# Expert tiles from the thirteenth on: loaded as 32x32 blocks and turned by VectorE, where TensorE transposed every tile

## The chip, the cores and the metric

The kernel runs on one core of one Trainium2 chip. The metric is the device time of one execution in microseconds (us). Three runs of the kernel before gave a median of 213.78 us (213.53 to 215.19).

## The reference, cut to what matters

The input holds 2 batches of 1024 tokens with 128 channels. First comes an attention-like mixer over the tokens of each batch, then a mixture of experts with a top-2 choice. The mixer's result is added to `x`; the part that this change touches is the second:

```python
gate_logits = xf @ Wg + bg                      # xf: layer-normed tokens, 2048 x 128
top_w, top_i = jax.lax.top_k(gate_logits, 2)
w_dense = ...                                   # softmax weights of the 2 chosen of 8 experts
for e in range(8):
    h = jax.nn.gelu(xf @ W1[e] + b1[e], approximate=False)   # 128 -> 512
    out = out + w_dense[:, e:e + 1] * (h @ W2[e] + b2[e])    # 512 -> 128
```

All of it is in float32.

## The kernel before, in words

Each engine has a program of its own, written out in order; semaphores tie them together. Nothing reorders the work: an instruction that waits holds everything behind it on its engine.

**Routing.** For each batch the kernel normalises the tokens, finds the two experts of each token and scatters a row for each choice to a scratch array in DRAM (`xs0_dram`, `xs1_dram`), so that rows of one expert lie together. GpSimd (POOL) does this by indirect DMAs (L436). A batch takes at most TB = 23 tiles of 128 rows; both make G = 46 tiles. A row is 128 channels and then one column (batch 0: where the result goes) or three (batch 1: also the weight and the token's number).

**Expert steps.** 48 steps `p` follow. In step `p`:

- SyncE (SP) has loaded tile `g` as 128 rows of 129 or 131 floats into `xs_sb` (L330), which lies in the memory of `qk_hi`; the trace writes it `qk_hi`. There are 30 such buffers.
- TensorE (PE) runs `hidden(p)` (L693), then `tokens(p + 2)`, the transpose of tile p + 2 (L593), then `outputs(p - 1)` (L702). A float32 product is two passes, so `hidden` and `outputs` are 8 matmul records each.
- ScalarE (ACT) runs four GELUs on `hidden(p)` (L867) and copies the transposed tile from PSUM into `xt_sb` (L860).
- VectorE (DVE) adds the bias to the result of tile p - 2 (`add_bias`, L1201), copies the first weights of the expert of tile p + 2 (`first_weights`, L1124), and does what `within` gives it. `outputs(g)` waits for `add_bias(g - 2)`.
- POOL scatters each tile's result to `ys0_dram` or `ys1_dram` (L442).

**The end of a batch.** When all results of batch 0 have been scattered, SP loads them back in four quarters (`load_results(0)`, L337). In steps 37 to 44 DVE combines them (`combine_first`, L1213 and L1215; the trace writes the tile `negz`); the first of these waits for the first quarter. PE then transposes each quarter (L667) and DVE adds it to `x` (L1206). Batch 1 is loaded back after the expert steps, and its last four tiles go through `spread` (L682) rather than through DRAM. PE adds it up at L670.

**Order on SP.** SP's program is: all tile loads of batch 0 (after its rows have been scattered), all tile loads of batch 1 (after its own), `load_results(0)`, one half of the output, `load_results(1)`, the rest of the output.

Of the kernel before, what the change touches and what calls it, by code (L numbers as in the profile page):

```python
# [13 lines left out]
P = 128  # L14
# [4 lines left out]
def metaformer_block(  # L19
# [24 lines left out]
    G = B * TB  # L44
    RING = 4
    QUARTERS = 4
    ROWS = 30
    RESULTS = 16
    LOOK = 4
    LAST = 4  # L50
# [7 lines left out]
    with ExitStack() as ctx:  # L58
        def sb(name, shape, dt=F32):
            return ctx.enter_context(nc.sbuf_tensor(name, shape, dt))  # L60
# [70 lines left out]

        w1_sb = sb("w1_sb", [P, E, H + HT])
        w1_now = sb("w1_now", [P, RING, H + HT])
        xt_sb = sb("xt_sb", [P, 2, P])
        w2_sb = sb("w2_sb", [P, E, HT, C])
        b2_sb = sb("b2_sb", [P, E, C])

# [1 line left out]
        rstd0, rvar0 = (seeds[:, k * N:(k + 1) * N].rearrange("p (h n) -> p h n", n=HALF) for k in range(2))  # L139
        xf_rows = seeds[:, :].rearrange("p (k t c) -> p k t c", k=TOP, c=C + 3)  # L140
        DST, WEIGHT, TOKEN = C, C + 1, C + 2
        xs_sb = qk_hi.bitcast(F32)[:, :, :, :].rearrange("p b w n -> p (b w n)")[:, 0:ROWS * (C + 3)].rearrange("p (r c) -> p r c", c=C + 3)
        one_hot = qk_lo[:, :, :, :].rearrange("p b w n -> p (b w) n")
        ys_sb = s_rows[:, 0:RESULTS * C // N, :].rearrange("p k n -> p (k n)").rearrange("p (r c) -> p r c", c=C)

# [43 lines left out]
        dst_set, xf_copied, pads_zeroed, pads_set = (  # L189
            sem("dst_set"), sem("xf_copied"), sem("pads_zeroed"), sem("pads_set"))  # L190
        y_in = [[sem(f"y{b}_in{q}") for q in range(QUARTERS)] for b in range(B)]
        xs_in = [sem(f"xs_in{r}") for r in range(ROWS)]
        ys_out = [sem(f"ys_out{r}") for r in range(RESULTS)]
        xs_tr, xt_done, hid_mm, gelu_done = (
            sem("xs_tr"), sem("xt_done"), sem("hid_mm"), sem("gelu_done"))
# [56 lines left out]
        def token_bank(g):  # L252

            return ps_h[:, g, 0:P] if g < 2 else ps_x


        def mixed(b, q):
            return b * QUARTERS + q + 1
# [42 lines left out]
        @block.sync  # L301
        def _(sp):
            for u in range(N_X):
                sp.dma_start(x_sb[:, u // 2, cols(u % 2)], x[u // 2, :, cols(u % 2)]).then_inc(x_in[u], 16)
                if u == 1:
                    sp.dma_start(conv_wt_sb[:, :], conv_wt).then_inc(conv_in, 16)

            sp.wait_ge(pads_set, 2)
            for xs_dram, width in ((xs0_dram, C + 1), (xs1_dram, C + 3)):
                for pad, (at, to) in zip(pads, PADS):  # L310
                    sp.dma_start(xs_dram[at * P:to * P, :].rearrange("(g p) c -> p g c", p=P), pad[:, :, 0:width]).then_inc(pads_in, 16)

            sp.dma_start(w1_sb[:, :, 0:H], w1.rearrange("e c h -> c e h")).then_inc(w1_in, 16)
            sp.dma_start(w1_sb[:, :, H:], b1t).then_inc(b_in, 16)
            sp.dma_start(w2_sb[:, :, :, :].rearrange("p e t c -> p e (t c)"), w2.rearrange("e p t c -> p e (t c)")).then_inc(w2_in, 16)
            sp.dma_start(b2_sb[:, :, :].rearrange("p e n -> p (e n)"),
                         b2.rearrange("e n -> (e n)").partition_broadcast(P)).then_inc(b_in, 16)

            sp.wait_ge(zeros_set, 1)
            sp.dma_start(ys1_dram[0:TOP * N, :].rearrange("(g p) c -> p g c", p=P),  # L320
                         zeros[:, :].unsqueeze(1).to_broadcast([P, TOP * NT, C])).then_inc(y1_zeroed, 16)

            sp.wait_ge(row_mm, B * NT)
            for b in range(B):
                sp.wait_ge(scattered[b], 16 * TOP * NT)
                for g in range(b * TB, (b + 1) * TB):
                    if g >= ROWS:
                        sp.wait_ge(ys_out[(g - ROWS) % RESULTS], scatters((g - ROWS) % RESULTS, g - ROWS + 1))
                    tile_rows = slice((g - b * TB) * P, (g - b * TB + 1) * P)
                    sp.dma_start(xs_sb[:, g % ROWS, 0:C + 1 + 2 * b], (xs0_dram, xs1_dram)[b][tile_rows, :]).then_inc(xs_in[g % ROWS], 16)  # L330

            def load_results(b):
                for r in range(RESULTS):
                    sp.wait_ge(ys_out[r], scatters(r, (TB, KEPT)[b]))
                for q in range(QUARTERS):
                    rows = TOP * N // QUARTERS
# [12 lines left out]
            for q in range(QUARTERS):  # L349
                sp.wait_ge(out_done, mixed(1, q))  # L350
                sp.dma_start(out[1, :, quarter(q)], x_sb[:, 1, quarter(q)]).then_inc(stored, 16)
            sp.wait_ge(stored, 16 * (2 + QUARTERS))

        @block.gpsimd
        def _(pool):
# [81 lines left out]
                                                    xf_rows[:, k, i, 0:C + 1 + 2 * b], None).then_inc(scattered[b], 16)  # L437

            def scatter_y(g):
                pool.wait_ge(xs_in[g % ROWS], 16 * (g // ROWS + 1))  # L440
                pool.wait_ge(y_done, g + 1)
                pool.indirect_dma_start((ys0_dram, ys1_dram)[g // TB], bass.IndirectOffsetOnAxis(xs_sb[:, g % ROWS, C:C + 1].bitcast(I32), 0),  # L442
                                        ys_sb[:, g % RESULTS, :], None).then_inc(ys_out[g % RESULTS], 16)

            FIRST_RESULTS = 4
# [14 lines left out]
        def _(pe):  # L460
# [124 lines left out]


            def tokens(g):
                pe.wait_ge(xs_in[g % ROWS], g // ROWS * 16 + 16)
                if g < 2:
                    pe.wait_ge(negz_done, B * NT - 1)  # L590
                else:
                    pe.wait_ge(xt_done, g)
                pe.transpose(token_bank(g), xs_sb[:, g % ROWS, 0:C], ident[:, :]).then_inc(xs_tr, 1)  # L593

            def keep_warm(products, out):

# [87 lines left out]
            def hidden(g):  # L684

                pe.wait_ge(w1_set, g + 1)
                pe.wait_ge(xt_done, g + 1)
                if g < 2:
                    pe.wait_ge(xt_done, 2)
                if g >= 2:  # L690
                    pe.wait_ge(gelu_done, g - 1)
                for k in range(HT):
                    mm = pe.matmul(ps_h[:, g % 2, tile(k)], w1_now[:, g % RING, tile(k)],  # L693
                                   xt_sb[:, g % 2, :], start=True, stop=True)
                mm.then_inc(hid_mm, 1)

            def outputs(g):
# [14 lines left out]
            for p in range(STEPS):  # L712
                if p < G:
                    hidden(p)
                if p == 0:
                    pe.wait_ge(t_done, 2 * B - 1)
                if p + 2 < G:
                    tokens(p + 2)
                if 1 <= p <= G:
                    outputs(p - 1)  # L720
                if p == 4:
                    route_rank(B - 1)
                if p == 0:
# [14 lines left out]
        def _(act):  # L738
# [116 lines left out]

            def copy_tokens(g):
                act.wait_ge(xs_tr, g + 1)
                if g >= 2:
                    act.wait_ge(hid_mm, g - 1)
                act.activation(xt_sb[:, g % 2, :], token_bank(g), ACT.Copy).then_inc(xt_done, 1)  # L860

            def gelu(g):
                act.wait_ge(hid_mm, g + 1)
# [7 lines left out]
            def step(p):  # L871
                if p < G:
                    gelu(p)
                if p + 2 < G:
# [25 lines left out]
        def _(dve):  # L900
# [218 lines left out]
            def first_weights(g):  # L1119
                if g >= RING:  # L1120
# [3 lines left out]
                dve.tensor_copy(w1_now[:, g % RING, :], w1_sb[:, bass.ds(expert[g], 1), :].rearrange("p o h -> p (o h)"))\  # L1124
                    .then_inc(w1_set, 1)

            def copy_normed(b, n):

                half = (slice(NT // 2, NT), slice(0, NT // 2))[n]
# [91 lines left out]
            def set_one_hot(n):  # L1221

                g = KEPT + n
                dve.wait_ge(xs_in[g % ROWS], 16 * (g // ROWS + 1))
                if n == 0:
                    dve.wait_ge(nos_set, 1)
                dve.tensor_scalar(one_hot[:, n, :], n_nos[:, :], xs_sb[:, g % ROWS, TOKEN:TOKEN + 1], None, ALU.is_equal)\
                    .then_inc(one_hot_done, 1)

            def split_result(n):  # L1230

                g = KEPT + n
                y, w = ys_sb[:, g % RESULTS, :], xs_sb[:, g % ROWS, WEIGHT:WEIGHT + 1]
# [40 lines left out]
            for p in range(STEPS):  # L1274
# [4 lines left out]
                within(p, 0)  # L1279
                if p + 2 < G:  # L1280
                    first_weights(p + 2)
                within(p, 1)
                if p == MAP_READY:
                    dve.wait_ge(map_done, B)
# [50 lines left out]
```

## Time and profile before

| | |
|---|---|
| median of three runs | 213.78 us |
| the profiled execution: its own time | 213.42 us |
| its span | 211.5 us |
| outside its span | 1.92 us |
| PE busy | 199.8 us, 94% |
| DVE busy | 133.0 us, 63% |
| ACT busy | 126.7 us, 60% |
| POOL busy | 84.1 us, 40% |

The span is the stretch from the first to the last instruction that the profiler saw. Times of the trace count from its start. A busy PE is not a PE at its peak, since matmuls overlap and their ends are modelled; the pace of the steps is read from the starts of instructions. SPq is SP's queue of DMA issues: a row there tells when SP issued a transfer and how long the issue held SP, and not when the data arrived, which "to landing" tells.

### The profile page before, as it was taken

How to read it: one execution, taken by the hardware profiler on the slowest of the kernel's cores; microseconds unless marked ns; L12 is line 12 of the kernel's file. 1: busy time of each engine (PE TensorE's matmuls, PEld its weight loads, DVE VectorE, ACT ScalarE, POOL GpSimd, SP SyncE). 2: the span in 40 equal slices, each digit the busy share in tenths (PEclk: the TensorE clock that was granted, in tenths of full speed). 3: DMA queues.
4: the chain of work that ended last, by engine and by line, in shares of the span. 5: the costliest groups of instructions: out<-in, count | busy, mean ns of one | idle time of the engine just before them, and what ended most of it. 6: DMA issues, size and time to landing. Idle time of an engine off the chain costs nothing.

```text
span 211.5 us, 4574 instructions
## 1 busy us (share of the span) xinstructions
PE 199.8 (94%) x1340; PEld 164.8 (78%) x1340; DVE 133.0 (63%) x412; ACT 126.7 (60%) x352; POOL 84.1 (40%) x169
## 2 busy tenths in 40 slices
PE   7879997999999988699999999999999999999994
PEld 5438884555558867466579999999999999999893
DVE  0396979597569896977468984333333346666743
ACT  2653795964612868444645887666766677667450
POOL 8700000000001407776000477777777777755000
PEclk9999999999999999999999999999999999999999
DMA  5999999700000001111462011113663145112342
GB/s 135 290 186 166 189 346 388 229 2 0 0 3 0 0 0 42 50 60 52 96 143 52 29 52 51 54 51 99 157 167 88 52 130 173 51 50 79 112 150 99
DMA packets 26679, 21.54 MB, mean 102 GB/s; under 512 B 3840, under 2 KB 22528, under 8 KB 26656
## 3 DMA queue, kind: packets, MB, share of 16 engines
q1 hardware_dynamic: 23712, 16.30, 31.2%
q0 software_dynamic: 2368, 4.89, 6.9%
q8 instruction: 11, 0.18, 0.4%
q10 hardware_dynamic: 576, 0.08, 0.3%
q14 instruction: 12, 0.10, 0.2%
HBM read 11.21 MB, written 10.04 MB: 100 GB/s over the span
## 4 chain that ended last, share of the span: by engine, by line
PE 78%; DVE 11%; issue 5%; DMA 2%; ACT 2%; SPq 0%; DVEq 0%
PE ps_s L693 19%; PE ps_s L702 19%; PE ps_o L548 12%; PE ps_s L504 5%; PE ps_s L530 5%; DVE s_rows L945 3%; PE ps_o L593 2%; DMA x_sb<-x 2%; PE ps_o L504 2%; PE ps_a L482 2%; PE ps_a L493 2%; PE ps_a L682 1%; DVE newt L914 1%; PE ps_s L670 1%; PE ps_a L466 1%
## 5 line engine op out<-in xcount | busy, mean ns | idle before, releaser
L867 ACT ACTIVATE plan<-ps_s,w_now 128x128 f32<-128x128 f32 x184 | 52.5, 368 | 30.5 <-PE ps_s L693 30.4
L442 POOL DMA_INDIRECT ys_scratch<-s_rows,qk_hi x42 | 40.7, 969 | 34.8 <-DVE s_rows L1201 26.9
L702 PE MATMUL ps_s<-w_sb,plan 128*128 x368 | 48.9, 276 | 0.2 <-ACT plan L867 0.2
L693 PE MATMUL ps_s<-xt_sb,w_now 128*128 128x128 f32 x368 | 49.1, 276 | 0.0
L693 PEld LDWEIGHTS ps_s<-xt_sb,w_now 128*128 128x128 f32 x368 | 44.8, 192 | 0.6 <-DVE w_now L1124 0.2
L702 PEld LDWEIGHTS ps_s<-w_sb,plan 128*128 128x128 f32 x368 | 44.7, 192 | 0.6 <-issue 0.4
L436 POOL DMA_INDIRECT xs_scratch<-seeds,slot_of x32 | 31.2, 975 | 17.2 <-issue 8.2
L1201 DVE TENSOR_TENSOR s_rows<-ps_s,b_sb 128x128 f32<-128x128 f32 x46 | 13.4, 291 | 39.1 <-PE ps_s L702 38.9
L548 PE MATMUL ps_o<-plan,vs_sb 128*128 128x512 f32 x64 | 30.5, 598 | 2.2 <-ACT plan L798 1.8
L775 ACT ACTIVATE plan<-s_rows,row_min 128x1024 f32<-128x1024 f32 x16 | 18.4, 1151 | 15.7 <-DVE s_rows L945 15.4
L798 ACT ACTIVATE plan<-negz,col_min 128x1024 f32<-128x1024 f32 x16 | 18.3, 1144 | 12.5 <-PE ps_o L548 8.2
L968 DVE CUSTOM_DVE_ANT_0 negz<-ps_s,lse_bc 128x1024 f32<-128x1024 f32 x16 | 19.4, 1220 | 5.2 <-PE ps_s L530 4.9
L530 PEld LDWEIGHTS ps_s<-ident,s_rows 128*128 128x128 f32 x128 | 14.6, 141 | 9.0 <-issue 5.8
L1124 DVE COPY w_now<-w_sb 128x516 f32 x46 | 19.8, 432 | 1.1 <-issue 1.1
L548 PEld LDWEIGHTS ps_o<-plan,vs_sb 128*128 128x128 f32 x64 | 10.9, 190 | 11.9 <-issue 9.5
L530 PE MATMUL ps_s<-ident,s_rows 128*128 128x128 f32 x128 | 16.6, 274 | 1.8 <-DVE col_min L968 1.0
L945 DVE TENSOR_SCALAR_CACHE_REDUCE s_rows<-ps_s 128x1024 f32<-128x1024 f32 x12 | 14.6, 1222 | 1.9 <-PE ps_s L504 1.4
L421 POOL CAST seeds<-token_nos 128x8 f32<-128x8 int32 x2 | 0.4, 200 | 38.6 <-DVE xn L919 38.6
L860 ACT ACTIVATE xt_sb<-ps_o 128x128 f32<-128x128 f32 x44 | 12.9, 294 | 0.0
L593 PE MATMUL ps_o<-ident,qk_hi 128*128 128x128 f32 x44 | 12.0, 274 | 0.0
L404 POOL TENSOR_TENSOR rsq<-rsq 128x8 f32<-128x8 f32 x3 | 0.6, 198 | 19.4 <-DVE rsq L1022 19.3
L504 PE MATMUL ps_s<-qk_hi 128*128 128x512 f32 x24 | 8.2, 423 | 0.0
(168 smaller groups left out, 264.6 us busy)
## 6 DMA issues: line engine op xcount, KB each, us to landing
w_sb<-w SPq DMA_DIRECT2D x2, 2048.0 KB, 17.0
qk_hi<-xs_scratch SPq DMA_DIRECT2D x23, 65.5 KB, 2.1
qk_hi<-xs_scratch SPq DMA_DIRECT2D x23, 64.5 KB, 2.2
x_sb<-x SPq DMA_DIRECT2D x4, 256.0 KB, 4.7
ys_scratch<-zeros SPq DMA_DIRECT2D x1, 1024.0 KB, 10.3
negz<-ys_scratch SPq DMA_DIRECT2D x4, 256.0 KB, 4.2
lse_bc<-ys_scratch SPq DMA_DIRECT2D x4, 256.0 KB, 4.4
xs_scratch<-negz SPq DMA_DIRECT2D x1, 786.0 KB, 15.5
```

Source lines behind the costliest of these rows:

```text
L436: pool.indirect_dma_start((xs0_dram, xs1_dram)[b], bass.IndirectOffsetOnAxis(slot_of[:, b, k, i:i + 1], 0), xf_rows[:, k, i, 0:C + 1 + 2 * ...
L442: pool.indirect_dma_start((ys0_dram, ys1_dram)[g // TB], bass.IndirectOffsetOnAxis(xs_sb[:, g % ROWS, C:C + 1].bitcast(I32), 0), ys_sb[:, ...
L504: mm = pe.matmul(out[:, h, :], a[:, b, stat, tile(i)], c[:, b, mov, cols(h)], start=(part == 0), stop=(part == 2))
L530: mm = pe.transpose(ps_s[:, i % 2, k // (NT // 2), tile(k % (NT // 2))], s_rows[:, k, tile(i)], ident[:, :])
L548: mm = pe.matmul(ps_o[:, h, :], vs_sb[:, j % 2, :], plan[:, j % 2, cols(h)], start=(i == 0), stop=(i == NT - 1))
L693: mm = pe.matmul(ps_h[:, g % 2, tile(k)], w1_now[:, g % RING, tile(k)], xt_sb[:, g % 2, :], start=True, stop=True)
L702: mm = pe.matmul(ps_y[:, g % 2, :], act_g[:, g % 4, tile(k)], w2_sb[:, bass.ds(expert[g], 1), k, :].rearrange("p o c -> p (o c)"), start=( ...
L775: act.activation(plan[:, j % 2, :], s_rows[:, j % NT, :], ACT.Exp, bias=row_min[:, j:j + 1], scale=-1.0, accum_out=row_sum[:, j:j + 1])\
L867: ins = act.activation(act_g[:, g % 4, tile(k)], ps_h[:, g % 2, tile(k)], ACT.Gelu, bias=w1_now[:, g % RING, H + k:H + k + 1])
L945: dve.tensor_scalar(s_rows[:, j % NT, :], row_buf(j % NT).rearrange("p h n -> p (h n)"), LOGIT_SCALE, BIG, ALU.mult, ALU.min, accum_out=ro ...
L968: dve.tensor_tensor_reduce(out=negz[:, j % 2, :], in0=ps_s[:, j % 2].rearrange("p h n -> p (h n)"), in1=lse_bc[:, j // NT, :], scale=1.0, ...
L1124: dve.tensor_copy(w1_now[:, g % RING, :], w1_sb[:, bass.ds(expert[g], 1), :].rearrange("p o h -> p (o h)"))\
```

## The change

The first twelve tiles stay as they were, but have no more than 129 columns each and buffers of their own (`xs_rows`). From tile 12 on, a tile comes as four DMAs. Each brings 32 of the 128 channels: for channels c to c + 31, it lays token `t * 32 + j` onto partition `c + j`, at columns `t * 32` to `t * 32 + 31`. The rows of a tile are thus cut into 4 x 128 pieces of 128 bytes. One VectorE instruction (`turn_blocks`) then transposes each of the 16 32x32 blocks by itself, which leaves the whole tile with channels on partitions, in `xt_sb`. PE's transpose and ACT's copy are gone for these 34 tiles. The one or three columns behind the channels come by one DMA for each batch (`xs_cols`). There are 18 block buffers; `xt_sb` has four buffers where it had two.

```diff
-    ROWS = 30
+    ROW_TILES = 12
+    BLOCKS = 18
+    BLK = 32
...
             for b in range(B):
                 sp.wait_ge(scattered[b], 16 * TOP * NT)
-                for g in range(b * TB, (b + 1) * TB):
-                    if g >= ROWS:
-                        sp.wait_ge(ys_out[(g - ROWS) % RESULTS], scatters((g - ROWS) % RESULTS, g - ROWS + 1))
-                    tile_rows = slice((g - b * TB) * P, (g - b * TB + 1) * P)
-                    sp.dma_start(xs_sb[:, g % ROWS, 0:C + 1 + 2 * b], (xs0_dram, xs1_dram)[b][tile_rows, :]).then_inc(xs_in[g % ROWS], 16)
+                xs_dram, start, width = (xs0_dram, xs1_dram)[b], b * TB, 1 + 2 * b
+                if b == 0:
+                    for g in range(ROW_TILES):
+                        sp.dma_start(xs_rows[:, g, :], xs_dram[g * P:(g + 1) * P, :]).then_inc(xs_in[g], 16)
+                for g in range(max(start, ROW_TILES), start + TB):
+                    n = g - ROW_TILES
+                    if n >= BLOCKS:
+                        sp.wait_ge(xt_turned, n - BLOCKS + 1)
+                    tile_rows = xs_dram[(g - start) * P:(g - start + 1) * P, :]
+                    for c in range(0, C, BLK):
+                        sp.dma_start(xs_blocks[c:c + BLK, n % BLOCKS, :].rearrange("j (t i) -> j t i", i=BLK),
+                                     tile_rows[:, c:c + BLK].rearrange("(t j) i -> j t i", j=BLK)).then_inc(block_in[n % BLOCKS], 16)
+                    if g == max(start, ROW_TILES) + 2:
+                        first = max(start, ROW_TILES)
+                        with nc.allow_non_contiguous_dma(reason="one to three columns of each row"):
+                            sp.dma_start(xs_cols[:, first - ROW_TILES:start + TB - ROW_TILES, 0:width],
+                                         xs_dram[(first - start) * P:, C:C + width].rearrange("(g p) c -> p g c", p=P)).then_inc(cols_in[b], 16)
...
-                if p + 2 < G:
+                if p + 2 < ROW_TILES:
                     tokens(p + 2)
...
+            def turn_blocks(g):
+
+                n = g - ROW_TILES
+                dve.wait_ge(block_in[n % BLOCKS], 16 * (P // BLK) * (n // BLOCKS + 1))
+                dve.wait_ge(hid_mm, g - RING + 1)
+                dve.transpose(xt_sb[:, g % RING, :], xs_blocks[:, n % BLOCKS, :]).then_inc(xt_turned, 1)
...
                 if p + 2 < G:
                     first_weights(p + 2)
+                if ROW_TILES <= p + 2 < G:
+                    turn_blocks(p + 2)
                 within(p, 1)
```

SP's program from the loads of batch 1 to those of the results of batch 0 (`negz`), before:

```order
L330 DMA qk_hi<-xs_scratch 128x131 [waits scattered1]
L330 DMA qk_hi<-xs_scratch 128x131 x6
L330 DMA qk_hi<-xs_scratch 128x131 [waits ys_out0]
L330 DMA qk_hi<-xs_scratch 128x131 [waits ys_out1]
...
L330 DMA qk_hi<-xs_scratch 128x131 [waits ys_out15]
L337 DMA negz<-ys_scratch 128x4x128 [waits ys_out8,ys_out9,ys_out7,ys_out10,ys_out6,ys_out11,ys_out5,ys_out12,ys_out4,ys_out13,ys_out3,ys_out14,ys_out2,ys_out15,ys_out1,ys_out0]
L337 DMA negz<-ys_scratch 128x4x128 x3
```

and now:

```order
L361 DMA qk_hi<-xs_scratch 32x4x32 [waits scattered1]
L361 DMA qk_hi<-xs_scratch 32x4x32 x11
L366 DMA qk_hi<-xs_scratch 128x23x3
L361 DMA qk_hi<-xs_scratch 32x4x32 x16
L361 DMA qk_hi<-xs_scratch 32x4x32 [waits xt_turned]
L361 DMA qk_hi<-xs_scratch 32x4x32 x3
...
L361 DMA qk_hi<-xs_scratch 32x4x32 [waits xt_turned]
L361 DMA qk_hi<-xs_scratch 32x4x32 x3
L374 DMA negz<-ys_scratch 128x4x128 [waits ys_out8,ys_out9,ys_out7,ys_out10,ys_out6,ys_out11,ys_out5,ys_out12,ys_out4,ys_out13,ys_out3,ys_out14,ys_out2,ys_out15,ys_out1,ys_out0]
L374 DMA negz<-ys_scratch 128x4x128 x3
```

Between the scatter of batch 1 and the first load of results SP issued 23 DMAs, and now issues 93 (92 blocks and one of columns).

DVE's program around step 37, where it first reads the results of batch 0 (L1213, now L1260; ISA is the register part of the instruction behind it), before:

```order
L1201 ISA [waits y_mm,ys_out3]
L1201 TENSOR_TENSOR s_rows<-ps_s,b2_sb 128x128
L1124 ISA [waits gelu_done,hid_mm]
L1124 COPY w1_now<-w1_sb 128x516
L1213 TENSOR_SCALAR negz<-negz,gate_wt 128x128 [waits y0_in0]
L1215 SCALAR_TENSOR_TENSOR negz<-negz,gate_wt 128x128 [waits scaled_first]
L287 TENSOR_LOAD tile_map
L1201 ISA [waits y_mm,ys_out4]
```

and now:

```order
L1248 ISA [waits y_mm,ys_out3]
L1248 TENSOR_TENSOR s_rows<-ps_s,b2_sb 128x128
L1164 ISA [waits gelu_done,hid_mm]
L1164 COPY w1_now<-w1_sb 128x516
L1172 STREAM_TRANSPOSE xt_sb<-qk_hi 128x128 [waits hid_mm,block_in9]
L1260 TENSOR_SCALAR negz<-negz,gate_wt 128x128 [waits y0_in0]
L1262 SCALAR_TENSOR_TENSOR negz<-negz,gate_wt 128x128 [waits scaled_first]
L312 TENSOR_LOAD tile_map
L1248 ISA [waits y_mm,ys_out4]
```

The transpose stands behind the copy of the weights in each step; the reading of the results of batch 0 stays in step 37, with the next `add_bias` behind it.

## Rows read from the trace of the kernel before

**Rows 1.** The page, part 1: busy time, share of the span, instructions.

```profile
PE 199.8 (94%) x1340; PEld 164.8 (78%) x1340; DVE 133.0 (63%) x412; ACT 126.7 (60%) x352; POOL 84.1 (40%) x169
```

**Rows 2.** The chain that ended last: start, us, what.

```profile
138.56 0.11 PE ps_o L593
138.67 0.89 PE ps_s L702 x8
...
186.42 0.89 PE ps_s L702 x8
...
208.78 0.42 DVE x_sb L1206
```

**Rows 3.** Timeline of PE's weight loads: start, us; a middle step and a late one.

```profile
139.29 0.97 PEld L693 LDWEIGHTS ps_s<-xt_sb,w_now 128*128 128x128 f32 x8
140.19 0.14 PEld L593 LDWEIGHTS ps_o<-ident,qk_hi 128*128 128x128 f32 x1
140.30 0.97 PEld L702 LDWEIGHTS ps_s<-w_sb,plan 128*128 128x128 f32 x8
...
195.28 0.97 PEld L693 LDWEIGHTS ps_s<-xt_sb,w_now 128*128 128x128 f32 x8
...
197.07 0.97 PEld L693 LDWEIGHTS ps_s<-xt_sb,w_now 128*128 128x128 f32 x8
```

**Rows 4.** Timeline of SP's DMA issues: start, how long it held SP.

```profile
101.47 4.70 SPq L330 DMA_DIRECT2D qk_hi<-xs_scratch  x10
...
101.95 0.43 SPq L330 DMA_DIRECT2D qk_hi<-xs_scratch  x1
...
110.96 1.31 SPq L330 DMA_DIRECT2D qk_hi<-xs_scratch  x1
...
145.13 0.32 SPq L330 DMA_DIRECT2D qk_hi<-xs_scratch  x1
...
146.94 1.86 SPq L330 DMA_DIRECT2D qk_hi<-xs_scratch  x1
...
171.39 2.02 SPq L337 DMA_DIRECT2D negz<-ys_scratch  x4
```

**Rows 5.** SP's issues by line: ns min/median/max, then time to landing of L330 and L337.

```profile
L311 SPq DMA_DIRECT2D xs_scratch<-negz x2: 391/1968/3546, 4.6 to 6.6; - x2
L314 SPq DMA_DIRECT2D w_sb<-b1t x1: 4098/4098/4098, 18.1 to 18.1; - x1
L330 SPq DMA_DIRECT2D qk_hi<-xs_scratch x46: 319/432/1863, 101.1 to 160.8; - x46
DMA to landing us min/median/max: 1.8/2.1/3.7
L337 SPq DMA_DIRECT2D negz<-ys_scratch x4: 370/498/507, 171.4 to 172.9; - x4
DMA to landing us min/median/max: 3.0/4.2/5.5
```

**Rows 6.** SP's waits: us in total, times, longest.

```profile
SPq L330 <- DMA xs_scratch<-seeds,slot_of: 32.4, 1, 32.4
```

**Rows 7.** Timeline of DVE in step 37.

```profile
181.78 0.29 DVE L1201 TENSOR_TENSOR s_rows<-ps_s,b_sb 128x128 f32<-128x128 f32 x1 [0.82 <-PE ps_s L702]
181.99 0.43 DVE L1124 COPY w_now<-w_sb 128x516 f32 x1
182.34 0.28 DVE L1213 TENSOR_SCALAR negz<-negz,gate_wt 128x128 f32<-128x128 f32 x1
182.66 0.35 DVE L1215 SCALAR_TENSOR_TENSOR negz<-negz,gate_wt 128x128 f32<-128x128 f32 x1
183.68 0.29 DVE L1201 TENSOR_TENSOR s_rows<-ps_s,b_sb 128x128 f32<-128x128 f32 x1 [0.67 <-PE ps_s L702]
```

**Rows 8.** The page, part 3: DMA queues, packets, MB, share of 16 engines' span.

```profile
q1 hardware_dynamic: 23712, 16.30, 31.2%
q0 software_dynamic: 2368, 4.89, 6.9%
q10 hardware_dynamic: 576, 0.08, 0.3%
```

**Rows 9.** Timeline of PE at the start of the kernel.

```profile
0.97 2.50 PE L598 MATMUL ps_o<-mean_w 128*128 128x128 f32 x10 [0.97 <-POOL eps_col L357]
9.34 1.58 PE L598 MATMUL ps_o<-mean_w 128*128 128x128 f32 x12
```

More of the change, by code:

```diff
@@ L133, in metaformer_block @@
         w1_now = sb("w1_now", [P, RING, H + HT])
-        xt_sb = sb("xt_sb", [P, 2, P])
+        xt_sb = sb("xt_sb", [P, RING, P])
         w2_sb = sb("w2_sb", [P, E, HT, C])
@@ L141, in metaformer_block @@
         DST, WEIGHT, TOKEN = C, C + 1, C + 2
-        xs_sb = qk_hi.bitcast(F32)[:, :, :, :].rearrange("p b w n -> p (b w n)")[:, 0:ROWS * (C + 3)].rearrange("p (r c) -> p r c", c=C + 3)
+        loaded = qk_hi.bitcast(F32)[:, :, :, :].rearrange("p b w n -> p (b w n)")
+        ROWS_END = ROW_TILES * (C + 1)
+        BLOCKS_END = ROWS_END + BLOCKS * C
+        xs_rows = loaded[:, 0:ROWS_END].rearrange("p (g c) -> p g c", c=C + 1)
+        xs_blocks = loaded[:, ROWS_END:BLOCKS_END].rearrange("p (r c) -> p r c", c=C)
+        xs_cols = loaded[:, BLOCKS_END:BLOCKS_END + (G - ROW_TILES) * 3].rearrange("p (g c) -> p g c", c=3)
         one_hot = qk_lo[:, :, :, :].rearrange("p b w n -> p (b w) n")
@@ L191, in metaformer_block @@
         y_in = [[sem(f"y{b}_in{q}") for q in range(QUARTERS)] for b in range(B)]
-        xs_in = [sem(f"xs_in{r}") for r in range(ROWS)]
+        xs_in = [sem(f"xs_in{g}") for g in range(ROW_TILES)]
+        block_in = [sem(f"block_in{r}") for r in range(BLOCKS)]
+        cols_in = [sem(f"cols_in{b}") for b in range(B)]
+        xt_turned = sem("xt_turned")
         ys_out = [sem(f"ys_out{r}") for r in range(RESULTS)]
@@ L254, in token_bank, with tile_column, wait_columns @@
             return ps_h[:, g, 0:P] if g < 2 else ps_x
+        def tile_column(g, c):
+            if g < ROW_TILES:
+                return xs_rows[:, g, C + c:C + c + 1]
+            return xs_cols[:, g - ROW_TILES, c:c + 1]
+        def wait_columns(engine, g):
+            if g < ROW_TILES:
+                engine.wait_ge(xs_in[g], 16)
+            elif g < TB:
+                engine.wait_ge(cols_in[0], 16)
+            else:
+                engine.wait_ge(cols_in[1], 16)
         def mixed(b, q):
@@ L439, in scatter_y @@
             def scatter_y(g):
-                pool.wait_ge(xs_in[g % ROWS], 16 * (g // ROWS + 1))
+                wait_columns(pool, g)
                 pool.wait_ge(y_done, g + 1)
-                pool.indirect_dma_start((ys0_dram, ys1_dram)[g // TB], bass.IndirectOffsetOnAxis(xs_sb[:, g % ROWS, C:C + 1].bitcast(I32), 0),
+                pool.indirect_dma_start((ys0_dram, ys1_dram)[g // TB], bass.IndirectOffsetOnAxis(tile_column(g, DST - C).bitcast(I32), 0),
                                         ys_sb[:, g % RESULTS, :], None).then_inc(ys_out[g % RESULTS], 16)
@@ L587, in tokens @@
             def tokens(g):
-                pe.wait_ge(xs_in[g % ROWS], g // ROWS * 16 + 16)
+                pe.wait_ge(xs_in[g], 16)
                 if g < 2:
@@ L592, in tokens @@
                     pe.wait_ge(xt_done, g)
-                pe.transpose(token_bank(g), xs_sb[:, g % ROWS, 0:C], ident[:, :]).then_inc(xs_tr, 1)
+                pe.transpose(token_bank(g), xs_rows[:, g, 0:C], ident[:, :]).then_inc(xs_tr, 1)
             def keep_warm(products, out):
@@ L686, in hidden @@
                 pe.wait_ge(w1_set, g + 1)
-                pe.wait_ge(xt_done, g + 1)
                 if g < 2:
                     pe.wait_ge(xt_done, 2)
+                elif g < ROW_TILES:
+                    pe.wait_ge(xt_done, g + 1)
+                else:
+                    pe.wait_ge(xt_turned, g - ROW_TILES + 1)
                 if g >= 2:
@@ L693, in hidden @@
                     mm = pe.matmul(ps_h[:, g % 2, tile(k)], w1_now[:, g % RING, tile(k)],
-                                   xt_sb[:, g % 2, :], start=True, stop=True)
+                                   xt_sb[:, g % RING, :], start=True, stop=True)
                 mm.then_inc(hid_mm, 1)
@@ L857, in copy_tokens @@
                 act.wait_ge(xs_tr, g + 1)
-                if g >= 2:
-                    act.wait_ge(hid_mm, g - 1)
-                act.activation(xt_sb[:, g % 2, :], token_bank(g), ACT.Copy).then_inc(xt_done, 1)
+                if g >= RING:
+                    act.wait_ge(hid_mm, g - RING + 1)
+                act.activation(xt_sb[:, g % RING, :], token_bank(g), ACT.Copy).then_inc(xt_done, 1)
             def gelu(g):
@@ L873, in step @@
                     gelu(p)
-                if p + 2 < G:
+                if p + 2 < ROW_TILES:
                     copy_tokens(p + 2)
@@ L1223, in set_one_hot @@
                 g = KEPT + n
-                dve.wait_ge(xs_in[g % ROWS], 16 * (g // ROWS + 1))
+                wait_columns(dve, g)
                 if n == 0:
                     dve.wait_ge(nos_set, 1)
-                dve.tensor_scalar(one_hot[:, n, :], n_nos[:, :], xs_sb[:, g % ROWS, TOKEN:TOKEN + 1], None, ALU.is_equal)\
+                dve.tensor_scalar(one_hot[:, n, :], n_nos[:, :], tile_column(g, TOKEN - C), None, ALU.is_equal)\
                     .then_inc(one_hot_done, 1)
@@ L1232, in split_result @@
                 g = KEPT + n
-                y, w = ys_sb[:, g % RESULTS, :], xs_sb[:, g % ROWS, WEIGHT:WEIGHT + 1]
+                y, w = ys_sb[:, g % RESULTS, :], tile_column(g, WEIGHT - C)
                 dve.wait_ge(y_done, g + 1)
```

## The prediction

> **What bounds the kernel now.** I read the page's busy times first, then the chain that ended last, then the timeline of PE, and last SP's issues, since the change puts its load there. PE is busy for 94% of the span [rows 1], and in the expert steps the chain is PE's alone: `hidden`, the transpose, `outputs`, without a gap [rows 2]. The weight loads give the pace. From the load of `hidden` to that of `outputs` in a middle step is 140.30 - 139.29 = 1.01 us, of which the transpose takes 140.30 - 140.19 = 0.11 us; `outputs` then takes 0.89 [rows 2, 3]. So a step with a transpose lasts 1.90 us; the last but one, which has none, lasts 197.07 - 195.28 = 1.79 us [rows 3]. So 0.11 us is what one transpose costs the chain. DVE, with 63%, has room [rows 1].
>
> The other thing to see is SP. It isn't on the chain, but its program is in order, and `load_results(0)` stands behind every tile load. Before, SP issued the first row loads of batch 1 at 145.13, as soon as POOL's scatter of that batch had landed, for which it had waited 32.4 us [rows 4, 6]; it was done in time to start `load_results(0)` at 171.39 [rows 4], eleven us before DVE wanted the data in step 37, at 182.34 [rows 7].
>
> **The change part by part.**
>
> *PE's transposes go:* 34 x 0.11 us = 3.7 us off the chain [rows 3], if nothing else takes their place. ACT's 34 copies go at no gain: ACT isn't on the chain in these steps.
>
> *DVE gets 34 transposes of 128x128.* No row shows one. The nearest are DVE's 128x128 operations at 0.28 to 0.35 us and the 128x516 copy at 0.43 [rows 7]; I take 0.3, near the 128x128 ones. In step 37 DVE still waits 0.67 us for PE at the next bias [rows 7], and that is one of its fuller steps. So this costs nothing while the blocks are there; without that cover, with DVE as the bound, it would be some 0.3 us a step. The Trainium skill ("VectorE: DVE Perf Modes", section "The three transpose paths") gives 311 ns for a 128x128 transpose of this kind in bf16; by it the sum would be the same.
>
> *SP's issues.* This term decides. Ten row loads issued one behind the other take 4.70 us, the last of them 0.43 [rows 4]: one starts (4.70 - 0.43) / 9 = 0.475 us behind the other. The nearest three-dimensional form are the four loads of results, 128x4x128: each held SP some 0.50 us, and four take 2.02 us, so one every 0.545 [rows 4, 5]. A block load has 128 pieces, as a row load, and three dimensions, as a load of results. So one costs between 0.475 and 0.545 us; I take the middle, 0.51. That is by issue, not by bytes: the loads of results carry four times as many rows for 0.07 us more. A tile is four issues, 2.04 us, where a step of PE is now to take 1.79.
>
> Batch 0 can afford it: 44 block loads from about 107 on end by 131, before batch 1 can start. The start of batch 1 at 145.13 doesn't move, since it hangs on POOL's scatter, whose inputs come before the first transpose that is removed. From there:
>
> - 92 block issues x 0.51 = 46.9 us (43.7 to 50.1).
> - One column load, of 2944 pieces of 12 bytes. No row shows one. Near it are a DMA of 1536 pieces that held SP 0.39 us and one of 1024 pieces of 16 bytes that held it 4.1 us, but behind megabytes of other loads [rows 5]. The queue in front is short here; I take 1.0 us (0.4 to 4.1).
> - Longer holds: among 46 row loads two held SP for 1.31 and 1.86 us instead of 0.43 [rows 4], 2.3 us more. The trace doesn't say why. With twice the issues they may double; I take 3.0 us (0 to 4.6).
>
> So `load_results(0)` starts at 145.1 + 46.9 + 1.0 + 3.0 = 196.0 instead of 171.39. SP's new waits for `xt_turned` cost nothing: tile 30 + m waits for the turn of tile 12 + m, some 18 steps back. The first quarter lands 4.2 us after its issue (3.0 to 5.5) [rows 5]: 200.2.
>
> *Who waits for it.* DVE in step 37 stops before the first combine, and behind it stand `add_bias(36)`, the weights and the turn of tile 40. `hidden(39)` can still run, and then PE stands: `outputs(38)` needs `add_bias(36)`. After the landing DVE needs the combine (182.34 to 183.01, 0.67 us) and the bias (0.29) [rows 7], and `outputs(38)` starts at about 201.2. Before it started at 186.42 [rows 2]. That is 14.8 us later, and all behind it moves along. Four of the removed transposes, those of steps 40 to 43, lie behind this point: -0.4 us. The gain of the other 30 is swallowed, because the landing is set by SP and not by PE.
>
> *PE's restart.* The kernel's first ten small products take 2.50 us, and twelve of the same a little later 1.58, so 1.32 for ten [rows 9]; PE had done nothing ahead of the first. A PE that has stood for over 10 us may again lose 2.50 - 1.32 = 1.2 us. I add 1.2 (0 to 2.5).
>
> **Sum:** 14.8 - 0.4 + 1.2 = 15.6 us on the profiled execution's 213.42, so **229.0 us**. The median of the runs shown is 213.78, 0.36 above that execution; I don't add it.
>
> With every term at its low end the first quarter lands at 145.1 + 43.7 + 0.4 + 3.0 = 192.2, eight us sooner and no loss at the restart: 219.8. With every term at its high end it lands at 145.1 + 50.1 + 4.1 + 4.6 + 5.5 = 209.4, 9.2 us later, and the restart costs 1.3 more: 239.5.
>
> Tiles alone would bound too, but less. The last one is issued by 196.0 and lands 2.1 later [rows 5], at 198.1; DVE needs 0.3 for it, so `hidden(45)` starts at about 198.5, and before at 197.1 [rows 3]. Without the wait for results the end would come 1.4 us later than before, not 3.7 sooner.
>
> **The rivals.**
>
> *SP's issues don't matter, and the kernel is faster.* If a block load, with a quarter of the partitions, holds SP for much less than a row load, the first quarter is there in time. DVE would come to it at about 182.3 - 3.0 = 179.3. Before, `add_bias(36)` ended at 183.97 [rows 7] and `outputs(38)` started at 186.42 [rows 2], which is 2.4 us of slack. So the quarter must land by 181.7 and be issued by 177.5: (177.5 - 145.1 - 4.0) / 92 = 0.31 us an issue is the point from which this decides. Then 213.4 - 3.7 = 209.7 us. Against it: even alone, after a pause, a row load holds SP 0.32 us [rows 5], and the pause to the next comes on top. The Trainium skill ("DMA: Bandwidth & Descriptors", section "Issuing engines are not separate DMA queues") says that the time a sequencer takes to initiate a DMA is usually small beside the DMA itself. By that rule this rival holds. The rows agree for one DMA, 0.43 beside 2.1 us to landing, but 93 of them in line behind each other are another matter. Chance 0.06.
>
> *A wash.* If a block load costs what a row load costs alone, 0.32 + 0.045 = 0.365 us, the 92 take 33.6 and the first quarter lands at 186.9, 13.3 us sooner than forecast: 229.0 - 13.3 - 1.2 = 214.5 us, since PE hardly stands. Chance 0.05.
>
> *The DMA engines, not SP, set the pace.* A tile is 512 pieces, 32 on each of 16 engines, and a block load 8. At 0.51 us an issue the engines keep up to 64 ns a piece. ACT's queue moved 576 packets of 139 bytes on average in 0.3% of 16 x 211.5 us, 17.6 ns each, and SP's took 31.2%, 44.5 ns each at 687 bytes [rows 8]: both speak against it. For it: the indirect queue's packets took 98.6 ns [rows 8], though of 2 KB. At that price a block load takes 0.79 us, 92 take 72.6, and the first quarter lands 25.7 us later than forecast, at some 255 us; from there down to the forecast is a continuum. The Trainium skill ("DMA: Bandwidth & Descriptors", section "Specifications") says that DMAs need at least 512 bytes for line rate and do a read-modify-write below. By that rule this rival would gain; the trace's small packets show no such price. Chance 0.09.
>
> **How the numbers follow.** The forecast, DVE waiting in step 37 for results that SP issues late, has 0.80, and is the predicted time. Its bounds are 219.8 to 239.5; the range reaches on a little into the rival of the DMA engines, to 242, and on the lower side to 219. Outside lie the two other rivals, half of the last, and little else. A change under 1% (2.1 us) can't be told here from none, as the three runs before lie 0.8% apart. Faster by over 1%: 0.06; within: 0.05; slower: 0.80 + 0.09 = 0.89.
>
> **What would show it.** In SP's queue, block loads 0.475 to 0.545 us apart, the first of batch 1 near 145, and the loads of results not before 191. Among DVE's waits, one of over 8 us for a DMA into `negz`, and a hole in PE's row in the slices behind step 39. Steps of 1.79 us from step 10 up to about step 21, and longer ones behind, of about 2.04 and more, as tiles arrive at SP's pace. DVE transposes near 0.3 us. The forecast is wrong if block issues come closer than 0.35 us, if they come at 0.5 but blocks land ever later behind their issue (then it is the DMA engines), or if `load_results(0)` starts in time.

## The result, and the profile after

The changed kernel takes 229.11 us in the median (227.54 to 231.73, five runs), 1.068 times the kernel before [1.064, 1.073], which took 214.24 us in the median of five runs. The forecast was 229.0.

The profiled execution took 231.73 us with a span of 229.9; it is the longest of the five, 1.8% above the shortest. About 1.5 us of that stand ahead of anything that changed: SP issued the first tile load at 102.56 where it was 101.09 before. A second trace of the same kernel, `changed_again` below, is of an execution of 229.07 us, and the account of the prediction gives both.

The page, for what [rows 1, 8] show of before: busy times, the clock in 40 slices, the number of small packets and SP's queue (q1).

```profile
PE 202.6 (88%) x1306; PEld 165.1 (72%) x1306; DVE 141.6 (62%) x446; ACT 121.2 (53%) x318; POOL 85.2 (37%) x169
PEclk9999999999999999999999999999999995559999
DMA packets 45751, 21.55 MB, mean 94 GB/s; under 512 B 27264, under 2 KB 41600, under 8 KB 45728
q1 hardware_dynamic: 42784, 16.31, 33.4%
L1172 DVE STREAM_TRANSPOSE xt_sb<-qk_hi 128x128 f32<-128x128 f32 x34 | 10.4, 305 | 11.8 <-DMA qk_hi<-xs_scratch 11.8
```

Before, the clock's row was

```profile
PEclk9999999999999999999999999999999999999999
```

PE's share has fallen from 94% to 88%, and its clock, full in every slice before, is at about half in three. The bytes are the same, and SP's queue has 1.8 times as many packets [rows 8]. VectorE turns a tile in 305 ns.

SP's issues, from the timeline (start, how long they held SP), for [rows 4]; L361 are block loads, L366 the columns of batch 1, L374 the results of batch 0:

```profile
146.85 6.71 SPq L361 DMA_DIRECT2D qk_hi<-xs_scratch  x12
153.60 0.45 SPq L366 DMA_DIRECT2D qk_hi<-xs_scratch  x1
154.09 1.76 SPq L361 DMA_DIRECT2D qk_hi<-xs_scratch  x1
...
159.72 37.83 SPq L361 DMA_DIRECT2D qk_hi<-xs_scratch  x71
198.10 2.02 SPq L374 DMA_DIRECT2D negz<-ys_scratch  x4
```

From the first block of batch 1 SP issues with hardly a pause for 51 us, and only then comes to the results of batch 0, at 198.10 instead of 171.39. Who waits for them is in the timelines of DVE and PE (start, us; in brackets the idle time before and what ended it), for [rows 2, 7]:

```profile
186.51 0.31 DVE L1172 STREAM_TRANSPOSE xt_sb<-qk_hi 128x128 f32<-128x128 f32 x1 [0.84 <-DMA qk_hi<-xs_scratch]
201.00 0.29 DVE L1260 TENSOR_SCALAR negz<-negz,gate_wt 128x128 f32<-128x128 f32 x1 [14.18 <-DMA negz<-ys_scratch]
201.33 0.35 DVE L1262 SCALAR_TENSOR_TENSOR negz<-negz,gate_wt 128x128 f32<-128x128 f32 x1
201.87 0.29 DVE L1248 TENSOR_TENSOR s_rows<-ps_s,b_sb 128x128 f32<-128x128 f32 x1 [0.19 <-issue]
...
186.93 1.13 PE L733 MATMUL ps_s<-xt_sb,w_now 128*128 128x128 f32 x8
202.41 2.07 PE L742 MATMUL ps_s<-w_sb,plan 128*128 x8 [14.35 <-DVE s_rows L1248]
```

DVE turns tile 39, stands 14.18 us for the first quarter of results, combines it, and does the bias that has been waiting behind it. PE, through with `hidden(39)`, stands 14.35 us for that bias. Its first eight passes afterwards take 2.07 us instead of about 1.1. The windows (busy us of PE, PEld, DVE, ACT and POOL, granted clock, DMA share, GB/s) tell why:

```profile
190.00:200.00 10.00, 0.00 (x0) 0.00 (x0) 0.00 (x0) 0.00 (x0) 0.00 (x0) 0.54 0.31 51
200.00:204.00 4.00, 1.59 (x7) 1.60 (x8) 2.54 (x9) 0.00 (x0) 0.96 (x1) 0.50 0.71 209
208.00:212.00 4.00, 4.00 (x39) 4.00 (x38) 3.08 (x11) 2.06 (x8) 1.77 (x2) 1.00 0.14 51
```

For ten microseconds no engine but the DMAs does anything. The clock falls to 0.50, 1.2 of 2.4 GHz, while PE stands, and is back at 1.00 by 208.

### The profile page after: what moved, and what is told of

Same layout as the page of the kernel before. It is cut to its first block, busy times and chain, and to the rows that moved or that the text cites. A ratio compares the mean times of both kernels' runs of the same rounds, so it can differ in the third digit from the quotient of the medians.

```text
span 229.9 us, 4574 instructions
## 1 busy us (share of the span) xinstructions
PE 202.6 (88%) x1306; PEld 165.1 (72%) x1306; DVE 141.6 (62%) x446; ACT 121.2 (53%) x318; POOL 85.2 (37%) x169
## 3 DMA queue, kind: packets, MB, share of 16 engines
q1 hardware_dynamic: 42784, 16.31, 33.4%
## 4 chain that ended last, share of the span: by engine, by line
PE 52%; SPq 19%; DVE 11%; issue 7%; DMA 5%; POOL 2%; ACT 2%; DVEq 0%; POOLq 0%
SPq L361 19%; PE ps_o L585 11%; PE ps_s L742 9%; PE ps_s L733 8%; PE ps_s L541 5%; PE ps_s L567 4%; DVE s_rows L985 2%; DMA x_sb<-x 2%; PE ps_o L541 2%; PE ps_a L519 2%; POOL xs_scratch L473 2%; PE ps_a L530 2%; PE ps_a L503 1%; DMA negz<-ys_scratch 1%; PE ps_a L507 1%
## 5 line engine op out<-in xcount | busy, mean ns | idle before, releaser
L742 PE MATMUL ps_s<-w_sb,plan 128*128 x368 | 50.7, 282 | 14.6 <-DVE s_rows L1248 14.4
L479 POOL DMA_INDIRECT ys_scratch<-s_rows,qk_hi x42 | 41.7, 992 | 50.6 <-DVE s_rows L1248 41.1
L742 PEld LDWEIGHTS ps_s<-w_sb,plan 128*128 128x128 f32 x368 | 46.3, 198 | 15.1 <-issue 15.0
L733 PE MATMUL ps_s<-xt_sb,w_now 128*128 128x128 f32 x368 | 50.3, 281 | 2.0 <-issue 1.9
L733 PEld LDWEIGHTS ps_s<-xt_sb,w_now 128*128 128x128 f32 x368 | 45.7, 195 | 3.4 <-issue 2.7
L838 ACT ACTIVATE plan<-negz,col_min 128x1024 f32<-128x1024 f32 x16 | 18.3, 1144 | 12.5 <-PE ps_o L585 8.2
L1164 DVE COPY w_now<-w_sb 128x516 f32 x46 | 20.4, 444 | 1.4 <-issue 1.1
L1172 DVE STREAM_TRANSPOSE xt_sb<-qk_hi 128x128 f32<-128x128 f32 x34 | 10.4, 305 | 11.8 <-DMA qk_hi<-xs_scratch 11.8
L1260 DVE TENSOR_SCALAR negz<-negz,gate_wt 128x128 f32<-128x128 f32 x8 | 2.0, 254 | 14.2 <-DMA negz<-ys_scratch 14.2
```

The source lines that it names most:

```text
L742: mm = pe.matmul(ps_y[:, g % 2, :], act_g[:, g % 4, tile(k)], w2_sb[:, bass.ds(expert[g], 1), k, :].rearrange("p o c -> p (o c)"), start=( ...
```

## The experiments

Four questions: is it the number of SP's issues or the small pieces; is it the place of the results behind them; what does PE's slow restart cost; and does the change gain what it promises once nothing waits?

### Many issues, no small pieces

The kernel before, with four loads of 32 whole rows for each tile from the thirteenth on:

```diff
-                    sp.dma_start(xs_sb[:, g % ROWS, 0:C + 1 + 2 * b], (xs0_dram, xs1_dram)[b][tile_rows, :]).then_inc(xs_in[g % ROWS], 16)
+                    part = P // parts(g)          # parts(g): 1 for g < 12, else 4
+                    for at in range(0, P, part):
+                        sp.dma_start(xs_sb[at:at + part, g % ROWS, 0:C + 1 + 2 * b],
+                                     (xs0_dram, xs1_dram)[b][tile_rows, :][at:at + part, :]).then_inc(xs_in[g % ROWS], 16)
```

> The kernel before, but from tile 12 on each tile is loaded by four DMAs of 32 whole rows (pieces of 516 or 524 bytes) instead of one of 128; TensorE still transposes. Theory (the number of issues in SP's queue): batch 1 has 92 issues at 0.475 us and some 6 us of long holds, so the loads of the results of batch 0 start near 195 instead of 171, DVE waits over 10 us for them in step 37, TensorE's clock falls, and the time is about 229 us (225 to 232). Rival (the small pieces are what costs): there are no small pieces here, so the time stays at 214 us. Second rival (DVE's transposes cost): none here either, 214 us.

Measured: 228.04 us, ratio 1.068 [1.063, 1.074]. No piece is under 512 bytes that was not before, VectorE turns nothing, TensorE transposes all tiles, and the time is that of the changed kernel. SP's and DVE's timelines:

```profile
187.28 0.75 DVE L1236 TENSOR_SCALAR qk_lo<-n_nos,qk_hi 128x1024 fp32r<-128x1024 f32 x1 [13.47 <-DMA qk_hi<-xs_scratch]
...
192.03 2.47 SPq L346 DMA_DIRECT2D negz<-ys_scratch  x4
```

One thing was not as expected. The wait is of the size foreseen, but not in step 37: it comes earlier, at `set_one_hot` (L1236), which needs the token numbers of tile 42. They come with the tile's row here, and in the changed kernel with the column load. So this run shows that issues in line cost this much without small pieces; which of the two waits comes first depends on what is loaded with what.

### Small pieces, few issues

The changed kernel with three or four tiles in one block DMA; the loop runs over nine groups instead of 34 tiles, and each DMA has three or four times the pieces. The column load stands behind the first group instead of the third tile.

```diff
-                    for c in range(0, C, BLK):
-                        sp.dma_start(xs_blocks[c:c + BLK, n % BLOCKS, :].rearrange("j (t i) -> j t i", i=BLK),
-                                     tile_rows[:, c:c + BLK].rearrange("(t j) i -> j t i", j=BLK)).then_inc(block_in[n % BLOCKS], 16)
+                    rows = xs_dram[(g - start) * P:(g - start + size) * P, :]
+                    for c in range(0, C, BLK):
+                        sp.dma_start(xs_blocks[c:c + BLK, n % BLOCKS:n % BLOCKS + size, :].rearrange("j g (t i) -> j (g t) i", i=BLK),
+                                     rows[:, c:c + BLK].rearrange("(t j) i -> j t i", j=BLK)).then_inc(block_in[k], 16)
```

> The changed kernel with three or four tiles in one block DMA: the same 128-byte pieces, the same transposes on DVE and TensorE, but 24 block issues in batch 1 instead of 92 (12 instead of 44 in batch 0). Theory (the number of issues): an issue of 512 pieces holds SP about 0.5 us, SP is through with batch 1 by about 162, the loads of results start when the scatter of tile 22 has landed, near 170, nothing waits, and 34 transposes less are left: 213.8 - 3.7 = about 210 us (208.5 to 211.5). Rival (small pieces at the DMA engines): the pieces are as many as in the changed kernel, so the wait for results or for blocks stays and the time is above 222 us.

Measured: 209.54 us, ratio 0.979 [0.976, 0.981]. With the same pieces and the same transposes it is 4.3 us faster than the kernel before. SP's timeline and that of PE's weight loads in two steps:

```profile
149.08 13.85 SPq L364 DMA_DIRECT2D qk_hi<-xs_scratch  x20
171.41 2.04 SPq L376 DMA_DIRECT2D negz<-ys_scratch  x4
...
149.89 0.97 PEld L735 LDWEIGHTS ps_s<-xt_sb,w_now 128*128 128x128 f32 x8
150.78 0.97 PEld L744 LDWEIGHTS ps_s<-w_sb,plan 128*128 128x128 f32 x8
151.68 0.97 PEld L735 LDWEIGHTS ps_s<-xt_sb,w_now 128*128 128x128 f32 x8
```

The transposes on the page (busy, mean ns | idle before):

```profile
L1175 DVE STREAM_TRANSPOSE xt_sb<-qk_hi 128x128 f32<-128x128 f32 x34 | 10.2, 301 | 0.0
```

SP is through by 163, the results are loaded at 171.41 as before, no transpose waits for a DMA, and a step lasts 151.68 - 149.89 = 1.79 us.

With two tiles in one DMA, 48 block issues in batch 1 instead of 92, the same edit with other group sizes:

> The changed kernel with two tiles in one block DMA: 48 block issues in batch 1 instead of 92, the pieces the same. Theory (the loads of results must be issued by about 177.5 us, so SP has 32 us for what stands ahead of them from 145 on): 48 at 0.475 to 0.545 are 23 to 26 us, the column load, a longer hold behind it and one or two refills 3 to 5, so they start between 172 and 177, DVE does not wait or waits under 2 us, TensorE's clock stays up: 210 us (209 to 212). Rival (the cost goes with the number of issues step by step, not with a point from which on it hides): half of the loss of 92 issues, so about 219 us.

Measured: 209.72 us, ratio 0.980 [0.977, 0.982]. SP's timeline:

```profile
148.38 25.99 SPq L364 DMA_DIRECT2D qk_hi<-xs_scratch  x44
174.93 2.12 SPq L376 DMA_DIRECT2D negz<-ys_scratch  x4
```

The second 24 issues cost nothing, though SP comes to the results 3.5 us later than with 24. So the cost doesn't grow issue by issue: with the results issued at 174.93 there is none, and with them issued at 195 to 198 it is some 15 us. The prediction's point of decision, 177.5, lies between; no run was made near it, so that it begins there is not shown.

### All issues, the results ahead of some of them

`load_results(0)` after the blocks of tile 35 instead of tile 45; the changed kernel otherwise:

```diff
+                    if g == 35:
+                        load_results(0)
...
-            load_results(0)
             store_half(0)
```

> The changed kernel, all of its 92 block issues kept, but the four loads of the results of batch 0 stand behind tile 35 in SP's program instead of behind tile 45. Theory (the place in SP's queue behind 92 issues): they start near 175 and land before DVE wants them; what is left is SP's pace for the blocks: the last tile is issued near 198 to 200 and lands 2 us later, so the last hidden starts at about 200 instead of 197, and the time is 216 us (214.5 to 219). Rival (the small pieces): the order changes little, and the time stays above 224 us.

Measured: 220.66 us, ratio 1.028 [1.022, 1.034]. The direction is as expected, 8.5 us less than the changed kernel, but the time lies above the range. Timelines of SP and DVE:

```profile
178.34 2.04 SPq L353 DMA_DIRECT2D negz<-ys_scratch  x4
180.41 20.12 SPq L370 DMA_DIRECT2D qk_hi<-xs_scratch  x40
...
185.92 0.31 DVE L1173 STREAM_TRANSPOSE xt_sb<-qk_hi 128x128 f32<-128x128 f32 x1 [4.74 <-DMA qk_hi<-xs_scratch]
```

The chain in order of time (start, us, what):

```profile
182.24 4.09 issue
186.33 2.05 PE ps_s L734 x8
188.38 1.71 PE ps_s L743 x8
190.09 1.48 PE ps_s L734 x8
```

Two windows, with columns as above:

```profile
180.00:185.00 5.00, 2.13 (x16) 1.94 (x16) 1.18 (x4) 1.42 (x6) 2.37 (x2) 0.94 0.94 256
185.00:190.00 5.00, 3.67 (x17) 3.70 (x18) 3.09 (x9) 1.14 (x4) 1.87 (x2) 0.50 0.34 47
```

The wait for results is gone; the tiles themselves now bound. Tile 36 is the first behind the result loads in the queue. Its blocks are issued 2 us later for them, and the DMA engines are 94% busy with a megabyte of results meanwhile; DVE waits 4.74 us for it and PE stands 4.09. With three smaller holes ahead of it (2.17, 1.02 and 0.12 us in the same chain) PE stands 7.4 us in all. After the long one the clock is at 0.50, and three products take 5.24 us instead of 2.68. Holes of 7.4 and 2.6 for the clock against 3.7 saved are 6.3; measured are 6.8 in the medians. The traced execution, 221.62 us, lies 8.2 above the traced one of the kernel before, and 1.4 of these stand ahead of the first tile load (102.45 against 101.09 us), so about 0.5 stays unexplained either way.

### What the restart costs

120 products more, thrown away, between `hidden` and `outputs` of step 39, to keep PE at work in the hole:

```diff
+                if p == MIX_FIRST + 2:
+                    keep_warm(120, ps_x)
```

> The changed kernel with 120 products more on TensorE, their result thrown away, between hidden and outputs of step 39, where TensorE stands for 14.5 us. They take about 13 us. Theory (TensorE restarts at half of its clock after the stall, which the trace of after shows as 0.50 to 0.54 granted up to 208 us and as some 2.9 us of longer products): the granted clock stays at 1.00, and the time falls by about 2.9 us, from 229.1 to 226.2 (225 to 227). Rival (the slower restart comes from DVE catching up, not from the clock): within 0.7 us of 229.1.

Measured: 241.1 us, ratio 1.126. The products were too many: one of them is two records, and 120 took 27.0 us in this trace, 12.5 more than the hole. The clock did stay at 1.00. With 58:

> The changed kernel with 58 products more on TensorE between hidden and outputs of step 39, their result thrown away. One such product is two records and took 27.0 us / 120 = 0.225 us in the run with 120 of them, so that run held TensorE for 27 us where the hole was 14.5; 58 take 13.0 us and fit. Theory (TensorE's clock is what makes the restart slow): granted clock 1.00 throughout, the first products after the hole at 0.89 us for eight, and 2.9 us less than the changed kernel: 226.2 us (225 to 227). Rival (the restart is slow because DVE catches up): within 0.7 us of 229.1.

Measured: 229.42 us, ratio 1.070 [1.065, 1.075]: no gain against the 229.11 of the changed kernel, though the trace had the clock at 1.00. So both were run beside each other:

> The changed kernel as it is, beside the next run on the same chip, since the run with 58 products more came from another chip than the changed kernel's own runs. Both theories: about 229 us, the first products after the hole at half the clock.

> The same kernel as the run with 58 products more. In its trace the clock stayed at 1.00 and from outputs(38) to the end of the span there were 25.1 us, where the changed kernel's trace has 27.5; yet the time was not lower. Theory (the restart does cost 2.4 us, and the results of batch 0 landed later in those runs for another reason that differs from run to run or chip to chip): on one chip it is 2 to 3 us below the changed kernel. Rival (the products themselves delay the landing, by what they do to SP or to the DMAs): within 0.7 us of the changed kernel again, with SP's issues of batch 1 taking longer from first to last than in the changed kernel beside it.

Measured: 230.20 us (1.077 [1.074, 1.080]) for the changed kernel and 228.66 (1.073 [1.068, 1.077]) with the products. The chain at PE's first product after the hole, of the changed kernel and then of the one with the products:

```profile
199.76 2.07 PE ps_s L742 x8
```

```profile
200.72 1.15 PE ps_s L742 x8
```

The window behind the hole, in the same order:

```profile
198.00:204.00 6.00, 4.24 (x20) 4.25 (x21) 4.93 (x18) 0.00 (x1) 2.43 (x3) 0.50 0.46 137
```

```profile
198.00:204.00 6.00, 5.20 (x45) 4.80 (x44) 4.01 (x15) 0.72 (x3) 1.91 (x2) 1.00 0.62 182
```

From that product to the end of the span there are 227.2 - 199.8 = 27.4 us with the clock fallen and 225.9 - 200.7 = 25.2 with it at 1.00; the earlier pair of traces gave 27.5 and 25.1. So the restart costs 2.2 us in this pair and 2.4 in the earlier one. That DVE, catching up, makes it slow does not fit: with the products, the same eight passes take 1.15 us instead of 2.07. The times don't show the gain cleanly: 1.5 us less in this pair, where 2 to 3 or less than 0.7 was expected, and 0.3 more in the earlier one, with intervals that overlap. The landing moves from run to run by as much. From the first block of batch 1 to the results SP took 49.3 us in this trace of the changed kernel and 51.3 in the first, 49.7 and 51.9 with the products. So each time SP took 0.4 to 0.6 us longer with them, and in the earlier pair it was held for 1.09 us at 197.04, where the changed kernel's trace has no such hold. That is the way of the rival that the products delay SP; the rival is not excluded, but 0.4 to 0.6 is too little to cancel the restart. That the restart costs 2.2 to 2.4 us is what the traces show; that the time falls by as much is not shown.

### Four tiles fewer on TensorE

The grouped kernel with the first eight tiles as rows instead of twelve:

```diff
-    ROW_TILES = 12
-    BLOCKS = 18
+    ROW_TILES = 8
+    BLOCKS = 22
```

> The changed kernel with three or four tiles in one block DMA, and only the first eight tiles as rows for TensorE: 38 transposes less on TensorE instead of 34. Theory (each costs the chain 0.11 us and nothing waits): 0.4 us less than with twelve tiles as rows, about 209.1 us. Rival (in steps 6 to 9 DVE is full with the routing of batch 1, and a transpose there delays its next bias): no gain or up to 1 us more, 209.5 to 210.5.

Measured: ratio 0.985 [0.977, 0.992], with three runs from 209.45 to 212.03 us: no gain against twelve, and too wide to tell a loss.

## Why the prediction came out as it did

**The mechanism** was the forecast one at each of its places: SP issues 92 blocks and a column load in line, the results come behind them, DVE waits for them in step 37 with `add_bias(36)` behind it, PE stands at `outputs(38)`. The two experiments at the two ends (many issues without small pieces: 228; small pieces with few issues: 209.5) leave the issues as the cause and take the rival of the DMA engines away. The share of SP's queue says the same: the engines' time on it rose from 31.2% of 16 x 211.5 us to 33.4% of 16 x 229.9 us, by 173 us. The 4352 row pieces that are gone took some 194 by the mean of 44.5 ns. So, as an estimate, the 21,760 small pieces (17,408 of blocks, the rest of columns) took about (173 + 194) / 21,760 = 17 ns each, near the 17.6 ns that the prediction read from ACT's queue. The Trainium skill ("DMA: Bandwidth & Descriptors", section "Specifications") gives 512 bytes as the least for line rate, with a read-modify-write below; at 17 ns for 128 bytes it may be below line rate. It is far from a bound here: the 8 pieces that a block load puts on each engine take 0.14 us by this estimate, and SP issues one block load in 0.475.

**The total hides misses that cancel.** That 229.0 met 229.11 to a tenth is luck: the terms missed by up to 4 us both ways, and the sum started from an execution of 213.42 us where the median beside the changed kernel was 214.24. By the terms of the sum, in the two traces:

| term | forecast | trace (231.73) | second trace (229.07) |
|---|---|---|---|
| first block of batch 1 | 145.1 | 146.85 | 146.12 |
| 92 block issues | 92 x 0.51 = 46.9 | 92 x 0.475 = 43.7 | 92 x 0.475 = 43.7 |
| column load | 1.0 | 0.45 | 0.43 |
| longer holds, and the rest | 3.0 | 7.1 | 5.2 |
| issue to landing of the first quarter | 4.2 | 2.9 | 2.9 |
| combine, bias, start of `outputs(38)` | 1.0 | 1.4 | 1.4 |
| from there to the end of the span | 25.9 | 27.5 | 27.4 |

- *The price of a block issue* was over by 7%. Three dimensions cost nothing; it is the 0.475 us of a row load. The bounds held.
- *The longer holds* missed, and their bound of 4.6 too, in both traces. Seven issues held SP for over 0.5 us instead of 0.43, by 6.2 us more in all (five by 4.0 in the second trace); 0.55 us more go between the last block and the first load of results, where SP passes sixteen waits. One hold of 1.76 us (1.72 in the second trace) stands right behind the column load, so that load seems to have cost 1.8 us rather than 0.45.
- *The landing* took 2.9 us where the low bound was 3.0.
- *The restart* was taken as 1.2 us from the kernel's start [rows 9]. The 25.9 held it and 0.4 less for four transposes. Measured are 27.5 and 27.4, and 25.1 and 25.2 without the clock's fall, which is what the kernel before had [rows 2]. So the restart costs 2.2 to 2.4, twice the 1.2 and inside the bound. The 0.4 of the four transposes doesn't show in the total: even at full clock the first three groups of products behind the hole take 203.07 - 200.72 = 2.35 us (`keep_warm_58_again`), where the same three take 2.01 two steps later.
- *"The start of batch 1 doesn't move"* held but for the execution's own shift: 146.85 and 146.12 in the two traces, with the first tile load 1.5 and 0.6 later than before.

**"Tiles alone would bound, but less"** was wrong in size: 1.4 us later than before was the working; with the results out of the way the kernel is 6.8 us slower than before. The working looked at the last tile only, as if PE could catch up by then. It can't: steps of 1.79 us last to step 26 in the changed kernel (`hidden` at 131.51 to 160.10), beyond the step 21 that was expected, but behind it tiles come late, and DVE waits 11.8 us for blocks in all. Each late tile leaves a hole where it is, the result loads push tile 36 back by bytes as well as by issues, and the clock falls in the longest hole.

**The gain** that SP swallowed is real: 4.3 us where 34 x 0.11 = 3.7 was worked out.

**The rule on issuing.** The Trainium skill ("DMA: Bandwidth & Descriptors", section "Issuing engines are not separate DMA queues") holds the time to initiate a DMA to be usually small beside the DMA. For one block it is: 0.43 us beside 2.0 us to landing. In a line of 93 the issues are what the landings wait for, 51 us of them.

## What to carry to other kernels

Count issues on a queue as you count instructions on an engine: price them from the spacing of a row in the queue's timeline, and look at what stands behind them in the same program, here a load that was issued eleven microseconds before DVE came to it and was pushed back by 27. Splitting a transfer into blocks is cheap in bytes and dear in issues; if the pattern allows, let one DMA carry the blocks of several tiles, which here turned a loss of 7% into a gain of 2%. A queue with slack costs nothing until its last issue is late, so work out the point from which it is.

## What the runs showed of the hardware

*A DMA issue has a price of its own that hardly depends on what it moves:* 0.475 us from one to the next with 128 pieces, on 32 partitions or 128; about 0.53 us with 512 pieces of 128 bytes in the blocks of four tiles; and 0.545 us with 512 pieces of 512 bytes in the loads of results, before [rows 4].

*SP's long holds coincide with packets of the instruction kind, but these are not paced by SP.* The DMA queues in the window of one hold, 147.6 to 149.1, show such a packet (packets, MB, share of the 16 engines):

```profile
q8 instruction: 1, 0.02, 4.0%
```

The holds at 160, 173 to 175 and 187 have one in their windows too, as have both of the kernel before [rows 4]; the hold of 1.76 us behind the column load has none. In the changed kernel, from 146 us on until SP is through, they come some 13 us apart, and the windows between have none. In the kernel before, though, two come between 112.5 and 146.9, where SP issues nothing until 145.13:

```profile
q8 instruction: 2, 0.03, 0.4%
```

So they don't come by SP's issues. PE's work fits better. Between 187 and 200 us the changed kernel's second trace, where PE stands, has none; the trace beside it, with the 58 products and the same program of SP, has one:

```profile
q8 instruction: 1, 0.02, 0.4%
```

Whose program these packets fetch is not shown, and that they hold the issue that they meet rests on a coincidence in time and not on an experiment. If they do, a line of issues meets more of them the longer it lasts.

*TensorE's clock falls to half when it stands.* In this kernel the page's row has it full in every slice up to the long hole. It was at 0.50 behind holes of 14.4 us and, with the results ahead, of 4.1 us, and the slow stretch behind them cost 2.2 to 2.4 and 2.6 us; with PE kept at work through the hole it stayed at 1.00. The Trainium skill ("TensorE: Matmul & The Clock Gate", section "Part 1: The HAM clock gate") has half clock as the state of an idle array, and full clock as what activity releases; the windows agree. The price is in the products right behind a hole, so by the traces a hole of 14 us costs nearly 17.
